# One-hot lookups of 512 samples, with the next pair's half written into padding slots

## The edit

From pair 1 on most lookups take the samples of two pairs, 512 columns. In one pair fields 4 to 8 are looked up for this pair and the next, in the following one fields 0 to 3. The 32 slots of a sample hold pair s from slot 0 (even s) or slot 5 (odd s), and the half that belongs to the next pair is written into the five slots that are padding for this one. The tenth field is looked up once, for the fourth and fifth pair together. A one-hot of 512 columns is made in chunks of at most 5, 4 and 4 blocks in the same three slots. Loops over pairs are unrolled on all engines, and the weights of layer 1 are put in the new order of features.

```diff
-EXTRA_PAIRS = (1, 2)
+EXTRA_PAIRS = (3, 4)
...
+SLOT_BLOCKS = KTS[0:ONEHOT_SLOTS]
+EVEN_FIRST, ODD_FIRST = (4, 5, 6, 7, 8), (0, 1, 2, 3)
+SHIFT = 5
...
+LOOKUPS = (
+    [(k, (0,)) for k in range(K1H)],
+    [(k, (1,)) for k in EVEN_FIRST] + [(k, (2, 1)) for k in ODD_FIRST],
+    [(k, (2, 3)) for k in EVEN_FIRST],
+    [(k, (4, 3)) for k in ODD_FIRST] + [(K1H, (4, 3))],
+    [(k, (4, 5)) for k in EVEN_FIRST],
+    [(k, (6, 5)) for k in ODD_FIRST],
+    [(k, (6, 7)) for k in EVEN_FIRST],
+    [(k, (7,)) for k in ODD_FIRST],
+)
...
+def plan_chunks():
+    chunks = []
+    for s, made in enumerate(LOOKUPS):
+        for i, (k, pairs) in enumerate(made):
+            begin = 0
+            while begin < KTS[k]:
+                room = [SLOT_BLOCKS[(len(chunks) + n) % ONEHOT_SLOTS] // len(pairs) for n in range(ONEHOT_SLOTS)]
+                left = KTS[k] - begin
+                count = next(n for n in range(1, 2 * ONEHOT_SLOTS) if sum((room * 2)[:n]) >= left)
+                size = min(room[0], -(-left // count))
+                chunks.append((s, i, begin, begin + size))
+                begin += size
+    return chunks
...
+def groups_after(s, i):
+    late = groups(s) - lookups(s)
+    return range(max(i + late, 0) if i else 0, max(i + late + 1, 0))
+def first_slot(s):
+    return SHIFT * (s % 2)
...
# SyncE
+            def load_ids(n):
+                if n >= ID_PLACES:
+                    s, _, end = ID_LOADS[n - ID_PLACES]
+                    sp.wait_ge(onehot_made, chunks_of(s, end - 1)[-1] + 1)
...
-            for part in range(2):
-                sp.wait_ge(onehot_made, ID_PARTS[part][1])
-                load_ids(1, part)
+            load_ids_of(1)
             load_table(K1H)
-            for part in range(2, len(ids_loaded)):
-                sp.wait_ge(onehot_made, min(ID_PARTS[part][1], K1H))
-                load_ids(1, part)
             sp.wait_ge(dense_placed, 1)
             load_dense_feature(1)
...
# VectorE
+                coming = [] if last else chunks_of_pair(s + 1)
+                begin, end = (1, 1 + ONEHOT_SLOTS) if first else (0, ONEHOT_SLOTS)
                 copy_blocks(s, 0, first)
-                if not last:
-                    begin, end = (EARLY, 2 * EARLY) if first else (0, ONEHOT_SLOTS)
-                    for k in range(begin, end):
-                        make_onehot(s + 1, k, False)
+                for c in coming[begin:end]:
+                    make_onehot(c)
...
                 copy_blocks(s, 1, first)
-                if not last:
-                    for k in range(end, lookups(s + 1)):
-                        make_onehot(s + 1, k, False)
-                        if first and k == 5:
-                            split_table(K1H)
+                for c in coming[end:]:
+                    make_onehot(c)
                 if first:
+                    split_table(K1H)
...
-            for k in range(EARLY):
-                make_onehot(1, k, False)
+            make_onehot(chunks_of_pair(1)[0])
...
# ScalarE
-                for k in range(lookups(s)):
-                    copy_lookup(s, k)
-                    if k == 0:
+                for i in range(lookups(s)):
+                    copy_lookup(s, i)
+                    if i == 0:
                         place_dense(s)
-                    if k == 1 and isinstance(s, int) and s == 1:
+                    if i == 2 and s == 1:
                         round_table(K1H)
...
# TensorE
+                elif i >= 2 and (s, i) != (1, EARLY):
+                    pe.wait_ge(lookup_copied, lookups_before(s) + i - 1)
+                for c in chunks_of(s, i):
+                    _, _, begin, end = CHUNKS[c]
+                    pe.wait_ge(onehot_made, c + 1)
+                    for kt in range(begin, end):
+                        for part, table in enumerate((table_hi[k], table_lo[k])):
+                            last_mm = pe.matmul(sums, table[0:KROWS, kt, :], onehot_block(c, kt),
+                                                start=kt + part == 0, stop=kt + part == KTS[k])
+                    last_mm.then_inc(chunk_multiplied, 1)
...
+                if (s, u) == (1, 0):
+                    pe.wait_ge(table_split, parts_split(K1H))
```

More of the change, by code:

```diff
@@ L51 @@
 ONEHOT_SLOTS = 3
-ID_PARTS = ((0, 1), (1, 3), (3, 6), (6, 10))
+SLOT_BLOCKS = KTS[0:ONEHOT_SLOTS]
+EVEN_FIRST, ODD_FIRST = (4, 5, 6, 7, 8), (0, 1, 2, 3)
+SHIFT = 5
+EXTRA_AT = len(ODD_FIRST)
+DENSE_AT = EXTRA_AT + 1
+GATHERED_AT = DENSE_AT + 1
+EVEN_FIRST_AT = GATHERED_AT + NGATHER - 1
+TABLE_AT = {k: n for n, k in enumerate(ODD_FIRST)} | {k: EVEN_FIRST_AT + n for n, k in enumerate(EVEN_FIRST)} | {
+    K1H: EXTRA_AT}
 EARLY = 2
@@ L82, in is_extra @@
 def is_extra(s):
-    return s in EXTRA_PAIRS if isinstance(s, int) else False
+    return s in EXTRA_PAIRS
 def extras_before(s):
-    return sum(p < s for p in EXTRA_PAIRS) if isinstance(s, int) else len(EXTRA_PAIRS)
+    return sum(p < s for p in EXTRA_PAIRS)
+LOOKUPS = (
[8 more added lines that the diff above has]
+)
@@ L90, in lookups @@
 def lookups(s):
-    return K1H + is_extra(s)
+    return len(LOOKUPS[s])
 def lookups_before(s):
-    return K1H * s + extras_before(s)
+    return sum(lookups(p) for p in range(s))
+def plan_chunks():
[11 more added lines that the diff above has]
+    return chunks
@@ new lines, with chunks_of, chunks_of_pair, plan_ids @@
+CHUNKS = plan_chunks()
+def chunks_of(s, i):
+    return [c for c, chunk in enumerate(CHUNKS) if chunk[0:2] == (s, i)]
+def chunks_of_pair(s):
+    return [c for c, chunk in enumerate(CHUNKS) if chunk[0] == s]
+def plan_ids():
+    loads = [(0, 0, 1)]
+    for s, made in enumerate(LOOKUPS):
+        i = 1 if s == 0 else 0
+        while i < len(made):
+            both = i + 1 < len(made) and len(made[i][1]) + len(made[i + 1][1]) == 2
+            loads.append((s, i, i + 1 + both))
+            i += 1 + both
+    return loads
@@ new lines, with load_width, ids_at @@
+ID_LOADS = plan_ids()
+ID_PLACES = 5
+ID_COLS = 2 * PAIR
+def load_width(n):
+    s, begin, end = ID_LOADS[n]
+    return sum(PAIR * len(LOOKUPS[s][i][1]) for i in range(begin, end))
+def ids_at(s, i):
+    n = next(n for n, (of, begin, end) in enumerate(ID_LOADS) if of == s and begin <= i < end)
+    begin = ID_COLS * (n % ID_PLACES) + PAIR * (i - ID_LOADS[n][1])
+    return n, begin, begin + PAIR * len(LOOKUPS[s][i][1])
+def groups_after(s, i):
+    late = groups(s) - lookups(s)
+    return range(max(i + late, 0) if i else 0, max(i + late + 1, 0))
@@ L133, in build @@
         table_hi = [sbuf(f"table_hi{k}", [128, KTS[k], D], f32r) for k in range(NTABLES)]
-        onehot = [sbuf(f"onehot{i}", [128, KTS[i], PAIR], f32r) for i in range(ONEHOT_SLOTS)]
-        ids = sbuf("ids", [128, NTABLES * PAIR], i16)
+        onehot = [sbuf(f"onehot{i}", [128, SLOT_BLOCKS[i] * PAIR], f32r) for i in range(ONEHOT_SLOTS)]
+        ids = sbuf("ids", [128, ID_PLACES * ID_COLS], i16)
         row_idx = sbuf("row_idx", [128, sum(KT_OF)], i32)
@@ L193, in staged_hi, with lookup_sums, in_gram_bank, onehot_block @@
             return t_bank[bank_of[n] - 2][0:KROWS, 0:kt, :]
-        def lookup_bank(k):
-            return x_bank[k % 2] if k < K1H else g_bank[0]
+        def lookup_sums(s, i):
+            if (s, i) == (1, EARLY):
+                return t_bank[TBANKS - 1][:, 0:PAIR // TILE, :].rearrange("d f p -> d (f p)")
+            bank = g_bank[0] if in_gram_bank(s, i) else x_bank[i % 2]
+            return bank[:, 0:PAIR * len(LOOKUPS[s][i][1])]
+        def in_gram_bank(s, i):
+            return i == lookups(s) - 1 and lookups(s) % 2 == 0
+        def onehot_block(c, kt):
+            s, i, begin, end = CHUNKS[c]
+            width = PAIR * len(LOOKUPS[s][i][1])
+            return onehot[c % ONEHOT_SLOTS][0:KROWS, width * (kt - begin):width * (kt - begin + 1)]
         def transpose_banks(s, u):
-            return TBANKS - 1 if isinstance(s, int) and s == 0 and u == 0 else TBANKS
+            return TBANKS - 1 if s == 0 and u == 0 else TBANKS
         def numbers(kt):
@@ L206, in build @@
         gathered = [[sem(f"gathered{u}_{g}") for g in range(NGRP)] for u in range(2)]
-        ids_loaded = [sem(f"ids_loaded{i}") for i in range(len(ID_PARTS))]
+        ids_loaded = [sem(f"ids_loaded{i}") for i in range(ID_PLACES)]
         row_idx_made = sem("row_idx_made")
@@ L223, in build @@
         onehot_made = sem("onehot_made")
-        lookup_done = sem("lookup_done")
+        chunk_multiplied = sem("chunk_multiplied")
         lookup_copied = sem("lookup_copied")
@@ L244, in build @@
         block = ctx.enter_context(nc.Block())
[L246 to L252, removed]
         def bank_blocks(u, i, j):
@@ L271, in _, with load_ids_of @@
         def _(sp):
[L272 to L283, removed]
+            def load_ids(n):
+                if n >= ID_PLACES:
+                    s, _, end = ID_LOADS[n - ID_PLACES]
+                    sp.wait_ge(onehot_made, chunks_of(s, end - 1)[-1] + 1)
```

(164 more changed lines are left out.)

## The computation

```python
e = jnp.stack([tbl_0[ids[:, 0]], ..., tbl_25[ids[:, 25]]], axis=1)      # (2048, 26, 128)
combined = jnp.concatenate([dense_output[:, None, :], e], axis=1)       # 27 vectors
interactions = jnp.einsum('bfd,bgd->bfg', combined, combined)
z = jnp.concatenate([dense_output, interactions[:, iu, ju]], axis=1)    # upper triangle
h = jnp.concatenate([z, r_dense_output], axis=1)
h = jnp.maximum(h @ W_top1 + b_top1, 0.0)     # 607 -> 512
h = jnp.maximum(h @ W_top2 + b_top2, 0.0)     # 512 -> 256
y = h @ W_top3                                # 256 -> 1
```

## Where the time went without the edit

| | before |
|---|---|
| median of 3 runs | 366.76 us (366.43 to 367.06) |
| the profiled execution | 366.87 us, its span 365.1 us |
| TensorE matmul busy (PE) | 347.9 us, 95% of the span |
| TensorE weight load (PEld) | 323.7 us |
| VectorE busy (DVE) | 247.2 us |
| ScalarE busy (ACT) | 185.7 us |
| GpSimd busy (POOL) | 256.5 us |
| granted TensorE clock | 1.0 |

### Its profile

How to read it: one execution, slowest core, us unless ns; L and a number is a source line. 1 busy time by engine, 2 the same in 40 slices (tenths; PEclk the granted TensorE clock), 3 DMA queues, 4 the chain that set the end, 5 groups by cost and what they waited for, 6 DMA issues and landing times.

```text
span 365.1 us, 9935 instructions
## 1 busy us (share of the span) xinstructions
PE 347.9 (95%) x4090; PEld 323.7 (89%) x4090; DVE 247.2 (68%) x245; ACT 185.7 (51%) x383; POOL 256.5 (70%) x278
## 2 busy tenths in 40 slices
PE   6977788999999999999999999999999999999997
PEld 5876788998899988998899988998899988998886
DVE  6999978939589294956669294956669294963130
ACT  2898547355534545444644545444643545444553
POOL 5777777777777777777777777777777777777020
PEclk9999999999999999999999999999999999999999
DMA  6992733342142312432233411432133311312110
GB/s 189 371 337 77 252 102 91 89 124 59 52 121 59 126 52 61 123 101 75 59 92 85 128 53 50 125 94 83 50 92 87 122 56 52 108 53 59 41 25 2
DMA packets 21222, 36.28 MB, mean 99 GB/s; under 512 B 6712, under 2 KB 13322, under 8 KB 21194
## 3 DMA queue, kind: packets, MB, share of 16 engines
q0 software_dynamic: 8704, 17.62, 16.9%
q1 hardware_dynamic: 12490, 18.26, 15.9%
HBM read 32.71 MB, written 0.01 MB: 90 GB/s over the span
## 4 chain that ended last, share of the span: by engine, by line
PE 83%; DVE 9%; DMA 3%; issue 2%; ACT 1%; SPq 1%; DVEq 0%
PE x_bank L640 35%; PE g_bank L682 15%; PE x_bank L713 11%; PE t_bank L656 8%; PE x_bank L728 7%; DVE onehot L433 6%; PE x_bank L701 4%; DMA table_raw<-tbl 3%; DVE table_lo L421 3%; PE g_bank L640 1%; PE t_bank L728 1%; PE x_bank L734 1%; DVE blocks L447 1%; PE g_bank L713 1%; SPq L274 0%
## 5 line engine op out<-in xcount | busy, mean ns | idle before, releaser
L393 POOL DMA_INDIRECT rows<-tbl,index x268 | 253.7, 947 | 83.0 <-issue 78.9
L433 DVE TENSOR_TENSOR onehot<-ids,row_number 128x2048 fp32r<-128x2048 int16 (+1 forms) x74 | 178.7, 2469 | 18.8 <-PE x_bank L640 16.9
L640 PE MATMUL x_bank<-onehot,table_hi 128*128 128x256 f32 x624 | 154.9, 289 | 8.3 <-issue 4.4
L640 PE MATMUL x_bank<-onehot,table_lo 128*128 128x256 f32 x624 | 151.3, 283 | 0.0
L640 PEld LDWEIGHTS x_bank<-onehot,table_hi 128*128 128x128 f32 x624 | 119.4, 191 | 13.0 <-issue 12.1
L640 PEld LDWEIGHTS x_bank<-onehot,table_lo 128*128 128x128 f32 x624 | 119.7, 192 | 0.0
L565 ACT ACTIVATE features<-x_bank 128x256 f32<-128x256 f32 x72 | 45.7, 635 | 84.9 <-PE x_bank L640 84.0
L447 DVE COPY blocks<-g_bank 26x208 f32<-26x208 f32 x128 | 46.6, 364 | 56.2 <-PE g_bank L682 52.0
L682 PEld LDWEIGHTS g_bank<-features 128*58 128x58 f32 x2048 | 57.6, 133 | 9.3 <-issue 4.3
L682 PE MATMUL g_bank<-features 128*58 128x52 f32 x2048 | 61.3, 217 | 2.6 <-ACT features L517 1.5
L529 ACT ACTIVATE blocks<-g_bank 26x208 f32<-26x208 f32 x128 | 43.2, 338 | 24.1 <-PE g_bank L682 22.1
(11 more groups left out here) (45 smaller groups left out, 125.5 us busy)
## 6 DMA issues: line engine op xcount, KB each, us to landing
rows<-tbl,index POOLq DMA_INDIRECT x268, 2.5
table_raw<-tbl SPq DMA_DIRECT2D x6, 512.0 KB, 12.6
table_raw<-tbl SPq DMA_DIRECT2D x4, 640.0 KB, 12.7
ids<-ids_onehot SPq DMA_DIRECT2D x8, 256.0 KB, 3.8
ids<-ids_onehot SPq DMA_DIRECT2D x8, 192.0 KB, 3.4
ids<-ids_onehot SPq DMA_DIRECT2D x8, 128.0 KB, 3.3
dense_feature<-dense_t SPq DMA_DIRECT2D x8, 128.0 KB
dense<-dense_t SPq DMA_DIRECT2D x8, 128.0 KB, 2.5
```

The source lines that it names most:

```text
L393: pool.indirect_dma_start(out=rows[u][:, n, :], out_offset=None, in_=tables[GATHER_FIELDS[n]], in_offset=bass.IndirectOffsetOnAxis(ap=inde ...
L433: dve.tensor_tensor(onehot[k % ONEHOT_SLOTS][0:KROWS, :, :], ids[0:KROWS, PAIR * k:PAIR * (k + 1)].unsqueeze(1).broadcast_to([KROWS, KTS[k ...
L640: last_mm = pe.matmul(lookup_bank(k)[:, 0:PAIR], table[0:KROWS, kt, :], onehot[k % ONEHOT_SLOTS][0:KROWS, kt, :], start=kt + part == 0, st ...
```

## Expected

TensorE sets the pace from pair 1; GpSimd's gathers limit the gain to 3 to 4 us. Gains of 5.7 and 2.4 us against a 5 us stall net about -3 us: 363.5 us predicted, range 361.8 to 367.5.

## On the chip

The kernel now needs 1.2% more time.

The changed kernel takes 371.23 us (median of 4 runs, 370.46 to 371.48) against 366.71 us for the kernel before: a ratio of 1.0119, 95% interval 1.0102 to 1.0137. It is slower, outside the stated range of 361.8 to 367.5 us. The profiled execution has a span of 369.7 us against 365.1 us.

What follows compares the result with a forecast made beforehand.

Steps and rivals of the forecast that it cites:

- Less work for TensorE: TensorE's lookups from pair 1 on: 488 matmuls disappear, each costing about 15 ns besides its columns; 4 to 7 us go, say 5.7.
- The early one-hot left out: Start: one early one-hot fewer before the copies of pair 0's Gram blocks, which TensorE's next Gram work awaits; about 2.4 us back.
- The stall in pair 1: Pair 1: ScalarE, in order, waits for the late dense feature and TensorE for ScalarE's copies; estimated 5 us of stall.
- the 3 us of expected gain: Net on TensorE of fewer matmuls, the start's gain and pair 1's stall: about -3 us.
- The 114 blocks of one-hot: Pair 1 makes 114 blocks of one-hot instead of 88; counted against the change, with no time of its own.
- The strongest way to slower: Pair 1: dense feature behind a table taking the median 12.7 us; TensorE stands 14 us instead of 5, end near 372.5 us.
- the 16% given to slower: Whole kernel: chance 0.16 of slower, against 0.75 faster and 0.09 within 0.2%.
- GpSimd as the bound on the gain: 268 gathers run unbroken from 2.7 to 336.9 us, so some 3 to 4 us is all that can come off.
- The tenth field's table: Pair 1: the extra table's load, like the dense feature's, queues behind the fourth lookup's one-hot, made around 60 us.

## Afterwards

### Why the prediction was wrong

The prediction was 363.5 us, faster; 371.23 us was measured, slower than the 366.71 us before. The forecast's sum set 8.1 us of gains (5.7 for fewer matmuls, 2.4 for an early one-hot left out) against a stall of 5 us. Measured were 4.1 us of gains with the loads in time, and 8.5 us lost because two loads come late.

**The main cause.** The change puts two loads that pair 1 needs, the dense feature and the tenth field's table, behind id loads in SyncE's order, and the last of those id loads waits until VectorE has made the one-hot of pair 1's fourth lookup, at 58.39 us. The dense feature lands at 65.14 us. ScalarE works in order and stands for 8.5 us before it places it; its copies of finished lookups stand behind that, so TensorE stands for 8.4 us, and VectorE for 7.4 us because its three slots are full. With both loads issued ahead of the waiting id loads, and nothing else altered, the kernel took 362.75 us: the order of the loads costs 8.5 us. With the late loads put into the kernel before, that took 373.59 us instead of 366.85.

**Less work for TensorE: right.** The forecast was 488 matmuls fewer and 4 to 7 us, taken as 5.7. A lookup matmul takes 229.4 ns for 512 columns against 120 ns for 256, which gives 488 x 10.6 ns = 5.2 us. The columns still cost their time. The Trainium skill, "TensorE: Matmul & The Clock Gate", section "Wait — 56ns, not 53.3ns?", gives 215.7 ns for back-to-back matmuls of 512 columns at the full clock, about 2.5 ns over the columns themselves. These lookups, in fp32r and with a weight load for every matmul, took 229.4 ns, and the measurement decides.

**The early one-hot left out: the amount right, partly by luck.** It was put at 2.4 us, by way of VectorE's copies that TensorE's Gram blocks wait for. TensorE began the Gram blocks of pair 0's second tile at 51.50 instead of 53.93 us, 2.4 us earlier. But the wait for VectorE's copies was only 0.6 us long before the change, and the Gram blocks behind it came 0.9 us earlier (43.76 instead of 44.62 us). Another 1.1 us went from the transposes that follow, where TensorE had waited 0.9 us (this may hang on the same change), and 0.5 us because the lookup behind them is now that of a smaller table (16 matmuls in 1.92 us instead of 20 in 2.40).

**The stall in pair 1: the term that was mis-sized.** The mechanism was named, ScalarE waiting in order for the dense feature and TensorE for ScalarE, but it was put at 5 us. TensorE stood for 8.4 us, from 57.9 us, where its third lookup ended, to 66.3 us. The pieces are the rest of the one-hot (to 58.39 us), the issue of three loads (the dense feature's at 59.26 us), its landing behind the table (5.88 us) and ScalarE's two instructions before TensorE may go on (to 66.28 us). The estimate had them in one lump. Together with the clock after it, moving the loads was worth 8.5 us, 3.5 more than forecast; that alone takes the 3 us of expected gain. It makes up nearly half of the 7.6 us by which the forecast was off.

**Smaller waits: not in the sum.** The other 4 us are gains that did not come even with the loads in time: 4.1 us where 8.1 were counted. Half a microsecond of them is the smaller price of a matmul, about 1.7 us are waits in pairs 1 and 3, and where the rest lies stays open. The 114 blocks of one-hot that VectorE makes in pair 1 instead of 88 were named, but given no price. With both loads early, the way from the Gram blocks of pair 0's second tile to the layer 1 matmuls behind pair 1's first Gram blocks took 37.0 us (51.39 to 88.36), in the kernel before 30.3 us (53.93 to 84.21). The columns explain 6.0 us of these 6.7: 72 matmuls of 229.4 ns and 52 of 120 ns against 140 of 120 ns. About 0.7 us is left, in a pair where VectorE makes one-hots without a break. The like holds for pair 3; rows of the changed kernel, then of the kernel before:

```profile
154.21 2.05 PE x_bank L720 x8
...
178.89 1.29 PE x_bank L794 x6
```

```profile
142.90 10.75 PE x_bank L640 x88
...
164.08 1.29 PE x_bank L713 x6
```

From the first lookup of pair 3 to the next layer 1 the changed kernel takes 24.7 us (154.21 to 178.89 us; as long with both loads early), the kernel before 21.2 us (142.90 to 164.08 us). The columns explain 2.4 us of the 3.5: 92 matmuls of 229.4 ns against 156 of 120 ns. About 1 us is left, in a stretch where VectorE made ten chunks of one-hot without a break (19.93 us). That VectorE's pace is the cause of these two remainders is read from the chain of waits, which runs through its one-hots there; no run tested it.

**The clock: not in the sum.** After standing, TensorE went on at a granted clock of 0.51, 1.2 GHz, and 32 matmuls of 256 columns took 5.92 us. With 60 matmuls of no use during the wait the clock stayed at 1.00, the same 32 took 4.09 us, and the kernel took 369.73 us: 1.5 of the 8.5 us.

**The strongest way to slower: the right one, given too little weight.** It had TensorE standing 14 us behind a table that takes 12.7 us to land, and 372.5 us. The queue did not take that long (the dense feature, behind the table, was there 6.75 us after the one-hot), yet the shorter wait and the clock were enough to turn the sign. It was a chain that the program text forces, one-hot, id load, table, dense feature, ScalarE, and the 16% given to slower were too few. That its 372.5 us lies near the 371.23 is partly luck: it set a stall of 14 us against gains of 8.1, where 8.5 and 4.1 were measured.

**GpSimd as the bound on the gain: right, seen only with the loads in time.** The forecast was that 268 gathers without a break leave 3 to 4 us to gain. With both loads early the gain is 4.1 us, and from 321.56 us on the chain of waits runs through the gathers, one in 1.25 us, to the transposes at 337.98 us. TensorE stood only 0.3 us for the last of them, so its own work was nearly as long. The changed kernel as it was never came that far: the transposes of its last tile began at 344.28 us, while the last gather was issued at 336.8 us.

**The tenth field's table.** With the dense feature early and the table still late the kernel took 368.48 us. ScalarE then stood 6.46 us, from 58.9 to 65.4 us, before rounding a table that TensorE first multiplies among the lookups for pair 3, about 105 us later. The prediction named both loads as late, but followed only the dense feature to ScalarE.

**What stays open.** VectorE, with 114 blocks of one-hot to make, paces the rest of pair 1 whether the loads are late or in time. With the loads in time the kernel ends on the gathers, so whether a lighter pair 1 would be worth anything is untested.

### What to carry to other kernels

When loads are put in a new order, follow every load that now stands behind a wait to its first reader, and ask what else stands behind that reader in its own engine's order; here a load of 128 KB held three engines. Size a stall piece by piece, from the event that releases the queue to the instruction that goes on, and add what the clock costs after it. Before work is taken off the busiest engine, look for the next one with an unbroken row of work (GpSimd here): it says how much can come off at all.

### What the runs showed of the hardware

ScalarE's strict order is visible in the trace: the sum of pair 1's second lookup had been finished before TensorE began its Gram blocks at 51.50 us, but ScalarE copied it only at 65.61 us, right behind the placing of the dense feature at 65.16 us. The Trainium skill, "TensorE: Matmul & The Clock Gate", section "Architectural detail: the array is 16× 32×32, not 1× 128×128", says that the queues of ScalarE and VectorE are strictly first in, first out; the trace agrees.

TensorE's granted clock fell to 1.2 GHz in one stand of 8.4 us, in a kernel where it was 0.98 or more in every other stretch, and the matmuls came back to 120 ns about 4 us after work began again. In the kernel before with late loads, where TensorE stood for 5.5 us, the stretch from 60 to 70 us shows 0.73. With only the dense feature early TensorE stood for 4.7 us, and that stretch shows 0.83. In none of the three did the stretch from 50 to 60 us show a lower clock.
